# First mix ahead of the last value products, its bias by accumulating transfers, and a rearranged front

**Profiler page.** How to read it: one execution, slowest core, us unless ns; L and a number is a source line. 1 busy time by engine, 2 the same in 40 slices (tenths; PEclk the granted TensorE clock), 3 DMA queues, 4 the chain that set the end, 5 groups by cost and what they waited for, 6 DMA issues and landing times.

```text
span 499.7 us, 10538 instructions
## 1 busy us (share of the span) xinstructions
PE 472.8 (95%) x3702; PEld 364.9 (73%) x3702; DVE 267.5 (54%) x594; ACT 262.5 (53%) x517; POOL 158.5 (32%) x266
## 2 busy tenths in 40 slices
PE   5999988999989999999999999999999999999892
PEld 4567664566756666668998989898998989886572
DVE  3865779976459998756333232323233333315654
ACT  1547151357546888876545554546555555535430
POOL 2560010188600687632112021121121020007772
PEclk9999998999989999999999999999999999999997
DMA  7923632224311487451011111111111111012444
GB/s 219 367 84 102 199 126 77 85 63 110 124 44 45 147 276 227 126 176 55 22 54 54 54 35 54 54 45 56 51 44 45 54 43 36 31 44 88 145 148 126
DMA packets 31824, 49.14 MB, mean 98 GB/s; under 512 B 5916, under 2 KB 16188, under 8 KB 31776
## 3 DMA queue, kind: packets, MB, share of 16 engines
q1 hardware_dynamic: 25040, 36.85, 23.0%
q0 software_dynamic: 5072, 11.47, 7.9%
q10 hardware_dynamic: 1664, 0.15, 0.3%
HBM read 37.79 MB, written 10.66 MB: 97 GB/s over the span
## 4 chain that ended last, share of the span: by engine, by line
PE 76%; DVE 12%; DMA 3%; ACT 3%; issue 2%; POOL 2%; SPq 0%; POOLq 0%; ACTq 0%; DVEq 0%
PE ps L835 20%; PE ps L818 19%; PE ps L736 12%; PE ps L756 11%; PE ps L627 3%; PE ps L610 3%; DVE hs L1281 2%; PE ps L771 2%; ACT hs L990 2%; DVE xres L1423 2%; PE ps L581 1%; POOL rt L528 1%; DMA xres<-in_x 1%; PE ps L679 1%; DVE wr L1159 1%
## 5 line engine op out<-in xcount | busy, mean ns | idle before, releaser
L1281 DVE SCALAR_TENSOR_TENSOR hs<-ps,hs 128x512 f16<-128x512 f32 (+1 forms) x156 | 100.2, 643 | 191.5 <-ACT hs L990 191.3
L987 ACT ACTIVATE ps<-ps 128x512 f32<-128x512 f32 (+1 forms) x156 | 85.1, 546 | 107.9 <-PE ps L736 61.1
L818 PE MATMUL ps<-rt,wr 128*128 128x256 f16 (+1 forms) x1104 | 117.3, 256 | 1.7 <-DVE rt L1449 1.3
L835 PE MATMUL ps<-wr,hs 128*128 x936 | 116.6, 273 | 0.0
L990 ACT ACTIVATE hs<-ps 128x512 f16<-128x512 f32 (+1 forms) x156 | 87.2, 559 | 55.3 <-PE ps L835 49.4
L818 PEld LDWEIGHTS ps<-rt,wr 128*128 x1104 | 94.6, 98 | 14.1 <-issue 4.2
L835 PEld LDWEIGHTS ps<-wr,hs 128*128 128x128 f16 x936 | 90.3, 98 | 10.0
L520 POOL DMA_INDIRECT rt<-yn_d,gidx x39 | 37.7, 965 | 159.2 <-PE ps L771 151.5
L508 POOL DMA_INDIRECT tok_d<-tok,place x32 | 36.9, 1153 | 41.2 <-DVE place L1380 31.7
L756 PE MATMUL ps<-wr,hs 128*128 128x256 f16 x384 | 48.0, 275 | 0.5 <-DVE xres L1423 0.5
L756 PE MATMUL ps<-ws,hs 128*128 128x256 f16 x384 | 46.4, 273 | 1.7 <-DVE xres L1423 1.3
(11 more groups left out here) (224 smaller groups left out, 429.3 us busy)
## 6 DMA issues: line engine op xcount, KB each, us to landing
stage<-in_W SPq DMA_DIRECT2D x48, 256.0 KB, 3.1
wr<-in_W SPq DMA_DIRECT2D x32, 256.0 KB, 3.9
yslot_d<-stage SPq DMA_DIRECT2D x16, 256.0 KB, 2.1
xres<-in_x SPq DMA_DIRECT2D x4, 512.0 KB, 10.3
wr<-in_ctxT SPq DMA_DIRECT2D x4, 512.0 KB, 10.8
yn_d<-wr POOLq DMA_DIRECT2D x4, 512.0 KB, 3.5
out_y<-xres SPq DMA_DIRECT2D x3, 512.0 KB, 3.5
band_d<-wr SPq DMA_DIRECT2D x4, 320.0 KB, 2.2
```

The costliest lines, as they stand in the source:

```text
L818: last = mm(ps[:, n % RH, f * cols:(f + 1) * cols], wtile(w, a, k, (FU * g + f) * P, P), xst[:, j % RR, c, k, 0:cols], start=(m == 0), sto ...
L835: last = mm(ps[:, YBANK + j % RR, h * D:(h + 1) * D], hs[:, n % RH, a, f * cols + h * P:f * cols + (h + 1) * P], vtile(w, c, FU * g + f), ...
L987: act.activation(ps[:, n % RH, 0:cols], ps[:, n % RH, 0:cols], ACT.Gelu, scale=1.0 / (SC * SC)).then_inc(s.g_ready, 1)
L1281: v.scalar_tensor_tensor(out=hs[:, n % RH, 1, 0:cols], in0=ps[:, n % RH, 0:cols], scalar=SC, in1=hs[:, n % RH, 0, 0:cols], op0=ALU.mult, o ...
```

**Starting point.**

| what | value |
|---|---|
| time, median of three runs | 501.15 us |
| time of the profiled execution | 501.43 us |
| span in the profile | 499.7 us |
| TensorE (PE) matmul busy | 472.8 us, 95% |
| VectorE (DVE) busy | 267.5 us, 54% |
| ScalarE (ACT) busy | 262.5 us, 53% |
| GpSimd (POOL) busy | 158.5 us, 32% |
| granted TensorE clock, mean | 0.986 |

**Task.**

```python
# B=4, L=512, D=256; 8 heads; 8 routed experts, 2 shared, F=1024; all float32
n = layernorm(x)
q, k, v = n @ Wq.T + bq, ctx @ Wk.T + bk, ctx @ Wv.T + bv     # heads split
corr = irfft(rfft(q) * conj(rfft(k)))                          # circular, over L
mean = corr.mean(heads and channels)                           # [B, L]
index = top_k(mean.mean(batch), 6); w = softmax(mean[:, index])
agg = sum_i w[:, i] * v[(pos + index[i]) % L]
x = x + tanh(g_xattn) * (agg @ Wo.T + bo)
m = layernorm(x)
r = sigmoid(m @ centroids.T); two experts of 8 by sigmoid(raw + routing_bias)
x = x + tanh(g_ffn) * (m + sum_shared gelu(m @ Wfc.T) @ Wproj.T
                         + sum_routed weight * gelu(m @ Wfc_e.T) @ Wproj_e.T)
```

**Change tried.** The order of TensorE's work is changed in the front and around the first mix. Six matrix products on a tile of ones run before the weights arrive. Wq is loaded by ScalarE's queue, and seven small loads become one, packed on the host. The reciprocal root for batch 1 is finished on VectorE, and ScalarE normalises two of its four tiles. z runs one batch ahead of its evacuation, in four banks instead of two. The first mix stands before the last two value products, and waits only for its own batch's u. The matrix product with the bias is gone: the bias, times the gate, is added to `xres` by four transfers from GpSimd's queue that accumulate.

```diff
@@ gpsimd
             def normalised(b):
-                newton(b, b - 1)
-                shifts(b)
-                if b >= 2:
+                if b == 1:
+                    pool.wait_ge(s.rstd_req, 1)
+                else:
+                    newton(b, b - 1)
+                    shifts(b)
                     pool.wait_ge(s.xnt_done, KD * (b - 1))
-                for n in range(b * TB, (b + 1) * TB):
+                for n in range(b * TB + (TB // 2 if b == 1 else 0), (b + 1) * TB):
...
             pool.wait_ge(s.gb_ready, 1)
-            pool.wait_ge(s.sums_ready, 1)
             for b in range(B):
-                pool.tensor_scalar(bobs[:, b, :], bob, spread[:, b:b + 1], 2.0 / P, ALU.mult, ALU.mult).then_inc(s.bobs_ready, 1)
+                tb = slice(b * TB, (b + 1) * TB)
+                pool.dma_start(xres[:, tb, :], bob.rearrange("p (a d) -> p a d", a=1).to_broadcast([P, TB, D]),
+                               accum_op=ALU.add).then_inc(res_in[b], 16)
@@ tensor
-            pe.wait_ge(s.w_in, 16 * 2)
+            pe.wait_ge(s.warm_ready, 1)
+            for i in range(6):
+                mm(ps[:, 3, 0:2 * P], warm[:, 0:P], warm[:, :], start=True, stop=True)
+            pe.wait_ge(s.w_in, 16)
+            pe.wait_ge(s.wq_in, 16)
...
-                if q >= 2:
-                    pe.wait_ge(s.z_taken, 2 * (q - 1))
+                if q >= 4:
+                    pe.wait_ge(s.z_taken, 2 * (q - 3))
                 for c in range(KD):
-                    last = mm(ps[:, 4 + q % 2, :], wkq[:, c, j * P:(j + 1) * P], ctxt[:, c, b * L:(b + 1) * L], start=(c == 0), stop=(c == KD - 1))
+                    last = mm(ps[:, 4 + q % 4, :], wkq[:, c, j * P:(j + 1) * P], ctxt[:, c, b * L:(b + 1) * L], start=(c == 0), stop=(c == KD - 1))
...
-            for b in range(B):
-                zjob(2 * b)
-                zjob(2 * b + 1)
-                xntjob(2 * b)
-                xntjob(2 * b + 1)
-                if b:
-                    bandjob(b - 1)
-            bandjob(B - 1)
...
+            zjobs(0)
+            rowsjobs(0)
+            zjobs(1)
+            rowsjobs(1)
+            zjobs(2)
+            bandjob(0)
+            zjobs(3)
+            rowsjobs(2)
+            bandjob(1)
+            rowsjobs(3)
+            bandjob(2)
+            bandjob(3)
...
-            outproducts()
             for b in range(B - 1):
                 gsumjob(b)
+            outproducts()
             gsumjob(B - 1).then_inc(s.gsum_done, 1)
...
-            for q in range(NT // 2):
+            for q in range(6):
                 ujob(q)
...
-                if b < 2:
-                    pe.wait_ge(s.u_taken, 2 * B)
-                    pe.wait_ge(s.const_ready, 4)
-                elif b == 3:
-                    pe.wait_ge(s.x2_ready, TB * 2)
+                pe.wait_ge(s.u_taken, 2 * (b + 1))
+                if b == 1:
+                    pe.wait_ge(s.u_taken, 2 * 3)
+                elif b == 2:
+                    pe.wait_ge(s.x2_ready, TB)
                 bank = mixbank(b)
-                pe.wait_ge(s.bobs_ready, b + 1)
-                mm(ps[:, bank, :], ones, bobs[:, b:b + 1, :].to_broadcast([P, 2, D]),
-                   start=True, stop=False, skip_group_check=True)
...
             mixjob(0)
+            for q in range(6, NT // 2):
+                ujob(q)
             mixjob(1)
@@ scalar
+            def rowshalf():
+                act.wait_ge(s.rstd_req, 1)
+                for n in range(TB, TB + TB // 2):
+                    act.activation(xn[:, n, :], xres[:, n, :], ACT.Identity, bias=rstd[:, n, 3:4], scale=rstd[:, n, 2:3]).then_inc(s.xn_more, 1)
@@ vector
+            def norm_second():
+                v.wait_ge(xin[1], 16)
+                rows_stats(1)
+                rstds(1, 1.0)
+                t = slice(TB, 2 * TB)
+                v.scalar_tensor_tensor(out=rstd[:, t, 3], in0=mv[:, t, 0], scalar=-1.0, in1=rstd[:, t, 2],
+                                       op0=ALU.mult, op1=ALU.mult).then_inc(s.rstd_req, 1)
...
+            v.memset(warm[:, :], 1.0).then_inc(s.warm_ready, 1)
             norm_first()
-            norm(1)
+            norm_second()
+            xntevac(0)
+            xntevac(1)
+            zevac(0)
+            zevac(1)
+            norm(2)
...
             def mixed(b):
+                v.wait_ge(res_in[b], 16)
...
             circulant(0)
+            uevac(2)
             circulant(1)
-            for p in range(RING + 2, RING + 4):
-                low(p)
             mixed(0)
             norm2_first()
-            for p in range(RING + 4, RING + 6):
-                low(p)
+            circulant(2)
             xtlow(0, 0)
             xtlow(0, 1)
-            circulant(2)
             mixed(1)
+            uevac(3)
             circulant(3)
-            for p in range(RING + 6, FRONT):
-                low(p)
+            split(0, 0)
             mixed(2)
-            split(0, 0)
```

More of the change, by code:

```diff
@@ L105, in build_kernel @@
         cent = sb("cent", [P, 2, KD, NE], F16)
-        rbias = sb("rbias", [P, NE])
+        pack = sb("pack", [P, 6 + KD * NE + 2 + NE])
+        warm = sb("warm", [P, 2 * P])
         slots = sb("slots", [P, NT, 2], U32)
@@ L133, in build_kernel @@
         craw = r6[:, 0:B * L].rearrange("p (b j) -> p b j", b=B)
-        bobs = region(1)[:, 2 * KD * 6 * P:2 * KD * 6 * P + B * D].rearrange("p (b d) -> p b d", b=B)
         circ = r5[:, 0:B * SKEW].rearrange("p (b j) -> p b j", b=B)
@@ L141, in build_kernel @@
         vecs = r6[:, o7:o7 + 32]
-        bkT, bqT, bvT = vecs[:, 0:2], vecs[:, 2:4], vecs[:, 4:6]
+        bkT, bqT, bvT = pack[:, 0:2], pack[:, 2:4], pack[:, 4:6]
+        centf = pack[:, 6:6 + KD * NE].rearrange("p (k e) -> p k e", k=KD)
+        graw = pack[:, 6 + KD * NE:8 + KD * NE]
+        rbias = pack[:, 8 + KD * NE:8 + KD * NE + NE]
         zbias, v1 = vecs[:, 6:8], vecs[:, 8:10]
@@ L145, in build_kernel @@
         sbp = vecs[:, 18:26].rearrange("p (k b) -> p k b", k=KD)
-        centf = r6[:, o7 + 32:o7 + 32 + KD * NE].rearrange("p (k e) -> p k e", k=KD)
         gsk = r6[:, 0:B * L].rearrange("p (b j) -> p b j", b=B)
@@ L162, in build_kernel @@
         sml = gates[0:B, 4:8]
-        gplus, gminus, spread, diag = sums[:, 0:4], sums[:, 4:8], sums[:, 8:12], sums[0:B, 12:16]
+        gplus, gminus, diag = sums[:, 0:4], sums[:, 4:8], sums[0:B, 12:16]
         top8 = rstd[0:B, 0:2, :].rearrange("p a b -> p (a b)")
@@ L205, in build_kernel @@
         yslot_d = nc.dram_tensor("yslot_d", [SLOTS, D], F32).ap()
-        names = ("x_in0 x_in1 x_in2 x_in3 w_in w2_in b_in ctx_in0 ctx_in1 ctx_in2 ctx_in3 bvb_ready small_in const_ready prod_done wkq_ready zbias_done zbias_ready v1_done wvo_done ubias_done wvo_ready "
+        names = ("x_in0 x_in1 x_in2 x_in3 w_in wq_in warm_ready xn_more w2_in b_in ctx_in0 ctx_in1 ctx_in2 ctx_in3 bvb_ready small_in const_ready prod_done wkq_ready zbias_done zbias_ready v1_done wvo_done ubias_done wvo_ready "
                  "z_done z_taken xn_first xn_ready xnt_done xnt_taken band_done band_taken u_done u_taken csum_done "
                  "band_out0 band_out1 band_out2 band_out3 skew_in0 skew_in1 skew_in2 skew_in3 gsum_done chain crow_ready crow_out circ_ready mix_done x2_ready "
-                 "sb_ready circ_in0 circ_in1 circ_in2 circ_in3 gb_ready norm_req z_half xnt_half band_half u_half xnt_more exp_req diag_ready sums_done sums_ready bobs_ready gate_done "
+                 "sb_ready circ_in0 circ_in1 circ_in2 circ_in3 gb_ready norm_req z_half xnt_half band_half u_half xnt_more exp_req diag_ready sums_done res_in0 res_in1 res_in2 res_in3 gate_done "
                  "rstd_req pool_chain newton_done norm_lead norm_first norm_ready yn_out0 yn_out1 xt_done xt_high xt_taken scaled base_done raw_done sig_req "
@@ L223, in build_kernel @@
         ctx_in = [s.ctx_in0, s.ctx_in1, s.ctx_in2, s.ctx_in3]
+        res_in = [s.res_in0, s.res_in1, s.res_in2, s.res_in3]
         circ_in = [s.circ_in0, s.circ_in1, s.circ_in2, s.circ_in3]
@@ L278, in mixbank, with lagged @@
         def mixbank(b):
-            return (4, 6, 2, 6)[b]
+            return (2, 4, 2, 6)[b]
+        def lagged(b, j, w):
+            a = craw[:, b, :]
+            return bass.AP(a.tensor, a.offset + L - 1 - j, [a.ap[0], [-1, w]])
         def combines(m):
@@ L325, in _ @@
             weight(1, "Wk", s.w_in)
-            weight(0, "Wq", s.w_in)
             cr = A["ctxT"].rearrange("(k p) t -> p k t", p=P)
@@ L539, in _ @@
             last.then_inc(s.prod_done, 1)
-            pe.wait_ge(s.b_in, 16 * 3)
+            pe.wait_ge(s.b_in, 16)
             for c in range(KD):
@@ L590, in xntjob @@
                 else:
-                    pe.wait_ge(s.xn_ready, b * TB)
+                    pe.wait_ge(s.xn_ready, b * TB - TB // 2)
+                    if b == 1:
+                        pe.wait_ge(s.xn_more, TB // 2)
                 if q >= 2:
@@ L629, in ujob, with rowsjobs, zjobs @@
                 last.then_inc(s.u_done, 1)
```

(88 more changed lines are left out.)

**After the run.** The edit saved 0.93% of the run time.

The changed kernel takes 495.74 us (median of nine runs, 494.98 to 498.92), against 501.09 us before (nine runs, 499.98 to 502.65). The medians differ by 5.35 us. The ratio is 0.9907, with a 95% interval of 0.9883 to 0.9932, which makes about 4.7 us. So the gain is clear of the noise but under 2%, and about half of the forecast 9.65 us.

A forecast was written before the change was run, and what follows sets the result against it. TensorE was taken to bound the first 100 us, so the sum is what leaves its stream: 501.15 us less 2.7 (front) and 9.4 (mix), plus 2.5 (new waits), gives 491.5 us, range 487 to 496.5 us.

The forecast's parts named there:

- should land in time: At the mixes: four accumulating 512 KB transfers, issued some 10 us ahead of need, land in time; a plain one takes 3.5 us.
- all new waits together: Around the mixes and first unit: batch 0's circulant needed some 8 us earlier and VectorE nearly full cost 2.5 us.
- the way to a slower kernel: Accumulating transfers take several times 3.5 us and delay the circulant's loads; first mix and norm 12 us later, 504 us; slower 0.04.
- The half speed of 1.7 us: Behind the second idle stretch in the mix: with no idle time there, about 1.7 us of half-speed loss goes.
- The bias products give 3.4 us: In the mixes: four bias products leave TensorE's stream, about 0.9 us each, 3.4 us in all.
- Moving the mix covers the waits: Two value products behind the first mix cover waits of 2.00 us (last evacuation) and 2.25 us (second norm).
- The front gives 2.7 us: Ahead of the last band: earlier batch 1 transposes, less perhaps half a microsecond from later root chains and evacuations, give 2.7 us.
- The step in it: Batch 1's root and tiles in the front: VectorE steps and tiles on two engines take about 3 us instead of 6.3.
- The warmed clock is worth nothing in the front: At the first products: a warmed clock only lengthens TensorE's 1.09 us idle time before batch 1's transposes; nothing counted.
- Every other engine fits under TensorE: Behind the arrival of batch 1's rows, in the first 100 us: TensorE is the limit, idling at two places only.
- nothing behind the first units changes: After the first units: nothing is faster or slower, so the gain stays to the end.

**Why the prediction had the direction right and the size wrong.**

The forecast was a gain of 9.65 us, to 491.5 us; the kernel took 495.74 us. The main cause of the missing gain: the four accumulating transfers that took the place of the bias products are in flight just when the softmax row goes to DRAM and comes back as the circulant. From 56 to 62 us the 16 transfer engines were 97% busy, nearly all of it with the accumulating transfers. The row's way out took 2.4 us instead of 1.2 (without transfers), and the four loads back took 8.9 us in the median, the first 7.62 us, instead of 3.8. So the first mix, moved forward, waited 4.58 us, and then lost 1.8 us at half speed. With three of the four transfers issued only when the circulant had landed, and nothing else changed, the kernel took 490.71 us instead of 495.74; with the transfers left out altogether, 490.57 us. The collision is worth 5.0 us, by the medians and by the ratios to the kernel before (0.9808 against 0.9907, whose intervals don't touch). That is all of what was missing: 4.3 us by the medians, 5 us by the ratios.

The Trainium skill, in "DMA: Bandwidth & Descriptors", section "Issuing engines are not separate DMA queues", says that transfers started by ScalarE, SyncE or GpSimd run on the same 16 DMA engines and interleave. By that rule a transfer on GpSimd's queue slows one on SyncE's, and the trace agrees: 8.9 us against 3.8 for the same loads.

Point by point:

- **The transfers "should land in time", since a plain one takes 3.5 us, and all new waits together cost 2.5 us.** This step failed. The transfers did land in time: they took 6.5 to 19.0 us, and VectorE awaited none of them. But the forecast asked only when they land, and its sum held nothing for what they delay. It had named this collision as the way to a slower kernel, at a price of 12 us, and left it 4% of the chances; it came true with 4.58 us of waiting and 1.8 us of half speed. So the term of new waits was mis-sized: behind the first value products TensorE had four new waits of 6.8 us in all (4.58, 1.87, 0.20 and 0.16) instead of 2.5. With three of the four transfers held back, the first of them was 0.96 us.
- **The half speed of 1.7 us "goes too", as no idle time is left.** This step failed with the one above. The half speed moved instead: 1.9 us were lost behind the second norm before, 1.8 us at the first mix after. It does go when the wait goes: with three transfers late, the mixes ran at full speed.
- **The bias products give 3.4 us.** Right: a mix took 4.3 us with one and 3.44 us without, so 3.4 us for four. But the transfers in their place cost more than that: with the matrix product put back, and all else as changed, the kernel took 492.62 us, 3.1 us less than the changed kernel. With their issue moved the transfers may be the better way (490.71 us), but there the intervals overlap (ratios of 0.9782 to 0.9834 against 0.979 to 0.9876).
- **Moving the mix covers the waits for the last evacuation and the second norm, 4.25 us.** Both went. But the last evacuation is no longer awaited wherever the mix stands, since its wait was loosened to its own batch; with the mix put back behind the value products (bias by matrix product) only the norm's wait returned, 2.26 us, and the time rose from 492.62 to 494.54 us. So the place itself is worth 1.9 us. That the other 2.00 us, the wait for the last evacuation, went by the looser wait is read from that trace, which has no wait ahead of the first mix; no run changed the wait alone.
- **The front gives 2.7 us.** It gave 4.3 us at the last band and 3.3 us at the first value product; two waits of half a microsecond took the rest. The step in it was sized well: root and tiles of batch 1 took 3.2 us (13.84 to 17.03) instead of 6.3. The excess over the forecast stands ahead of it, in the rows of batch 0: VectorE's first statistics started at 6.20 us instead of 8.20, with Wq on the other queue and seven small loads packed into one. The forecast had left this out, and no run took these two apart.
- **The warmed clock is worth nothing in the front.** Right in the trace: without the six products the last band ended 0.1 us later. They run 4.9 us and hold the first product up by 1.5 us, which eats most of what the higher clock saves. The Trainium skill, in "TensorE: Matmul & The Clock Gate", section "What's actually happening", has the array at 1.2 GHz when it was idle and at 2.4 GHz when busy; the durations agree with the two levels, 3.5 us for the first product unwarmed and 1.7 us warmed, though the row of the granted clock reads 1.00 there in both. The time without them was 498.35 us, with runs from 494.48 to 501.04, and what the profiled one of them (498.84 us) lost lay in later stretches of lower clock; if the products have a part in that, it wasn't shown.
- **Every other engine fits under TensorE, and nothing behind the first units changes.** A step that missed. Four weight splits were moved from between the mixes into the first two units, and VectorE, full there, came to the tokens of batch 1 late: TensorE waited 1.87 us at 107 us. This wait stands in the kernel without transfers too (1.92 us), so it is no part of the collision. It was read from the traces; no run moved the splits alone.

With three of the transfers held back the kernel took 490.71 us, near the forecast 491.5 us, but the agreement is in part luck. Against the kernel before, the spans differ by 10.9 us: 3.2 us are from the front, 4.25 from the two old waits, 3.4 from the bias products and 1.9 from the half speed behind the norm, less 3.2 us of new waits (0.96, 1.88 and two short ones). That makes 9.6 us, as forecast. The rest, more than a microsecond, is the half speed behind the dispatch totals, 1.7 us, which the profile before has and this one doesn't.

**What to carry to other kernels.**

When a job leaves a busy engine for the transfer engines, ask what else is on them at that moment, and above all whether a short transfer on the critical path shares the interval; landing in time is only half of the question. Hold bulk transfers back with a wait on the critical ones, if their own deadline allows: here holding three of four transfers back was worth 5 us. When work is moved forward, follow every input of it back, transfers too, and not just the one that used to end last.

**What the runs showed that was not expected.**

- Accumulating within on-chip memory filled the transfer engines (97% busy) at 132 GB/s; plain copies of the same size, also on the chip, did so at 299 GB/s. In the median one of 512 KB landed in 12.1 us against 5.6 us.
- Two megabytes of such plain copies delayed the circulant nearly as much (a wait of 3.40 us against 4.58).
- Equal waits had unequal consequences for TensorE's clock. A wait of 1.99 us for the dispatch totals was followed by half speed before (`down` in 2.20 us) and by full speed after (1.47 us); waits of 2.25 us before and 2.26 us in the run with the mix put back differed in the same way. Each such stretch is worth about 1.8 us, a third of the whole effect measured here, so single profiles can differ by it where their code doesn't: over its executions the kernel before, unchanged, had mean granted clocks from 0.983 to 0.996.
